# An attention stage over eight batches: one block with running counters in place of a block and a barrier for each phase

**Profiler page.** How to read it: one execution, slowest core, us unless ns; L and a number is a source line. 1 busy time by engine, 2 the same in 40 slices (tenths; PEclk the granted TensorE clock), 3 DMA queues, 4 the chain that set the end, 5 groups by cost and what they waited for, 6 DMA issues and landing times. The chain is left out here.

```text
span 3095.6 us, 33516 instructions
## 1 busy us (share of the span) xinstructions
PE 2447.5 (79%) x9976; PEld 1171.3 (38%) x9976; DVE 1900.7 (61%) x3089; ACT 1252.5 (40%) x2028; POOL 1385.1 (45%) x795
## 2 busy tenths in 40 slices
PE   5899899986489999955777778687787545999994
PEld 3334444433245555521222222232222113555552
DVE  3778788885433223222898889888888954322324
ACT  1455555554322222224646455564655423222220
POOL 2112222212235555404657565765757622555552
PEclk8899999998689999966989989898988866999997
DMA  3432233330631111123033130403213026211114
GB/s 85 62 45 49 44 55 48 49 44 8 241 146 44 44 45 45 38 89 95 22 97 75 51 96 31 112 21 105 72 34 86 24 92 249 74 45 45 43 43 180
DMA packets 139892, 222.39 MB, mean 72 GB/s; under 512 B 19940, under 2 KB 102756, under 8 KB 135620
## 3 DMA queue, kind: packets, MB, share of 16 engines
q1 hardware_dynamic: 119816, 178.58, 22.5%
q0 software_dynamic: 13632, 37.24, 3.8%
q10 hardware_dynamic: 6272, 4.46, 0.5%
HBM read 117.20 MB, written 44.04 MB: 52 GB/s over the span
## 5 line engine op out<-in xcount | busy, mean ns | idle before, releaser
L1084 DVE TENSOR_TENSOR_SCAN mamba_state<-mamba_decay,mamba_drive 128x512 f32<-128x512 f32 x512 | 597.1, 1208 | 188.5 <-PEq L63 91.2
L932 POOL TENSOR_TENSOR mamba_drive<-mamba_dtx,mamba_b_bc 128x2048 f32<-128x2048 f32 x128 | 579.4, 4531 | 257.2 <-DVE mamba_state L1084 235.1
L1750 PE MATMUL moe_h<-moe_w_all,moe_xs_t 128*128 x1136 | 538.4, 597 | 12.7 <-SPq L1656 12.7
L1011 ACT ACTIVATE mamba_decay<-mamba_dt,mamba_a_neg 128x512 f32<-128x512 f32 x512 | 350.2, 689 | 384.7 <-DVE mamba_state L1084 384.3
L408 ACT ACTIVATE att_probs<-att_st 128x512 f32<-128x512 f32 x512 | 290.8, 598 | 264.8 <-PE att_st L616 129.7
L464 DVE TENSOR_REDUCE att_negmax<-att_ring 128x1 f32<-128x512 f32 x512 | 338.2, 685 | 77.3 <-PE att_ring L591 69.6
L1164 PE MATMUL mamba_ya<-mamba_state,mamba_fold 128*64 128x512 f32 x1024 | 289.7, 696 | 97.1 <-DVE mamba_state L1091 90.6
L1680 POOL TENSOR_TENSOR moe_hid<-moe_up,moe_sil 128x512 f32<-128x512 f32 x142 | 179.3, 1263 | 342.5 <-issue 314.4
L1091 DVE TENSOR_TENSOR mamba_state<-mamba_state,mamba_cb 128x1024 f32<-128x1024 f32 x256 | 305.1, 1197 | 2.5 <-PE mamba_cb L1157 2.5
L1767 PE MATMUL moe_opx<-moe_w_all,moe_hid_t 128*128 x1136 | 282.3, 392 | 1.5 <-ACT moe_hid_t L1700 1.5
L1767 PEld LDWEIGHTS moe_opx<-moe_w_all,moe_hid_t 128*128 128x128 f32 x1136 | 204.8, 190 | 133.5 <-issue 112.0
(11 more groups left out here) (251 smaller groups left out, 3299.9 us busy)
## 6 DMA issues: line engine op xcount, KB each, us to landing
moe_w_all<-in_w_all SPq DMA_DIRECT2D x16, 1536.0 KB, 15.6
mamba_dt<-mamba_padded SPq DMA_DIRECT2D x32, 512.0 KB, 7.8
mamba_dtx<-mamba_expert_rows SPq DMA_DIRECT2D x32, 512.0 KB, 8.7
mamba_b_bc<-b_rows SPq DMA_DIRECT2D x128, 128.0 KB, 2.9
att_q<-att_part SPq DMA_DIRECT2D x96, 128.0 KB, 4.9
att_k<-att_part SPq DMA_DIRECT2D x96, 128.0 KB, 5.2
moe_b_all<-in_b_all SPq DMA_DIRECT2D x16, 640.0 KB, 16.7
moe_x_rows<-x_rows SPq DMA_DIRECT2D x8, 1024.0 KB, 9.8
```

The costliest lines, as they stand in the source:

```text
L932: nc.gpsimd.tensor_tensor(drive[:, m % 2, :, :], unit_of(source["dtx2"], m), over_blocks(b_bc[:, p % 2, :]), ALU.mult).then_inc(t["drive_r ...
L1011: nc.scalar.activation(decay[:, k % 2, :], source["dt2"][:, m % 2, i, :], ACT.Exp, scale=a_neg[:, m % 2, i, m // 2 % NP:m // 2 % NP + 1]). ...
L1084: nc.vector.tensor_tensor_scan(state[:, n % NSLOT, i, :], decay[:, k % 2, :], drive[:, n % 2, i, :], 0.0, ALU.mult, ALU.add).then_inc(t["s ...
L1750: last = nc.tensor.matmul(out[:, i % 2, :], xs_t[:, i % 2, c, :], w_all[:, bass.ds(e * WE + at + c * HID, HID)], start=(c == 0), stop=(c = ...
```

**Timings so far.**

| what | before |
|---|---|
| median of 3 runs | 3095.54 us (3091.67 to 3104.21) |
| profiled execution: time | 3097.42 us |
| profiled execution: span | 3095.6 us |
| granted TensorE clock, mean | 0.901 |
| attention: first transposed score of a core | 101.6 us |
| attention: last transposed score of a core | 744.5 us |
| x load of phases 1 to 7: first and last | 50.4 us and 518.8 us |
| PE / DVE / ACT busy over the whole span | 2447.5 / 1900.7 / 1252.5 us |

**Reference program.**

```python
x = x + 0.5 * _L0_ffn_ref(_layernorm(x, axis=-1), L0_ffn_w_freq_real, L0_ffn_w_freq_imag, L0_ffn_bias)
x = x + _L0_attn_ref(_layernorm(x, axis=-1), L0_attn_Wq, ..., L0_attn_beta)
x = x + 0.5 * _L0_ffn_ref(_layernorm(x, axis=-1), L0_ffn_w_freq_real, L0_ffn_w_freq_imag, L0_ffn_bias)

def _L0_attn_ref(x, Wq, bq, Wk, bk, Wv, bv, Wo, bo, gamma, beta):
    h = x + _positional_encoding(s, d, x.dtype)[None, :, :]
    q, k, v = (h @ Wq + bq), (h @ Wk + bk), (h @ Wv + bv)      # each split into 16 heads
    scores = jnp.einsum('bshd,bthd->bhst', q, k) / np.sqrt(DH)
    attn = jax.nn.softmax(scores, axis=-1)
    out = jnp.einsum('bhst,bthd->bshd', attn, v).reshape(b, s, d) @ Wo + bo
    y = h + out
    return (y - mean) * rsqrt(var + 1e-05) * gamma + beta
```

**Modification.** All 11 phases become one block. A plan, made ahead, gives each phase what every semaphore has reached at its start, and waits are made for that value plus the count in the phase; nothing is cleared and no barrier is left until the stage ends. The loop is gone: every phase has instructions of its own. What the barriers had ordered is now ordered by waits: the x load waits for the readers of x0, the stacks for the cores' score products, the rounded parts for the stacks that read them, and so on. The last products with v of a batch go into units 0 and 2 of the next phase, the copy of their outputs into unit 3, their transpose and normalisation into unit 6; the first two transposed scores of a batch go into the last two units of the phase before. The store of the output rows is issued after the next phase's x load, and its landing is waited for where its buffer is written again, and at the end of the stage.

```diff
-        def phase(cur, other, core=True, prologue=True, ahead_row=None, last_row=None):
+        class Phase:
...
+                if epilogue:
+                    self.turned[TURN_AT] = NG * cores - 1
...
+            def at(self, name, n=0):
+
+                return self.since[name] + n
...
+        plan, since, outputs = [], {}, {}
+        for number in range(NB + 3):
+            ph = Phase(number, {n: since[n] for n in since}, number - 2, min(max(number - 2, 0), NB), since["ring_done"] if since else 0, outputs)
...
+        with nc.Block() as block:
+
+            @block.sync
+            def _(sp):
+                for i, ph in enumerate(plan):
+                    at = ph.at
+                    if ph.ahead:
+                        if i:
+
+                            sp.wait_ge(t["norm_ready"], plan[i - 1].at("norm_ready", TT))
+                            sp.wait_ge(t["x0b_ready"], at("x0b_ready"))
+                        row = (ph.batch + 2) * S
+                        sp.dma_start(x0[:, :, :], token_major(x_d[row:row + S, :])).then_inc(t["x_loaded"], 16)
+                    if i and plan[i - 1].epilogue:
+                        row = (ph.batch - 2) * S
+                        sp.wait_ge(t["out_ready"], at("out_ready"))
+                        sp.dma_start(token_major(x_out_d[row:row + S, :]), out[:, :, :]).then_inc(t["x_stored"], 16)
+                    if ph.prologue:
...
+                        if ph.cores:
+                            sp.wait_ge(t["st_done"], UNITS * ph.cores)
...
-                    if prologue:
-                        sp.wait_ge(t["stacked1"], 16 * 2 * NPIECE)
-                        sp.wait_ge(nm_placed[0], 32)
-                    if epilogue:
-                        sp.wait_ge(t["x_stored"], 16)
...
 (ScalarE)
-                            if u > GU and u % GU == HG - 1:
-                                copy_outputs(u // GU - 1)
+                        if u % GU == HG - 1 and (core if u > GU else epilogue):
+                            copy_outputs(NG * ph.cores + u // GU - 1)
...
-                    if core:
-                        copy_outputs(NG - 1)
...
 (VectorE)
-                    if epilogue:
-                        normalise(NG - 1, -1)
...
 (TensorE)
                         if n == 0:
-                            pe.wait_ge(t["stacked0"], 16 * 2 * NPIECE)
+                            pe.wait_ge(t["stacked0"], at("stacked0", 16 * 2 * NPIECE))
+                        if n == UNITS // DC:
+                            pe.wait_ge(t["stacked1"], at("stacked1"))
...
                         for c in steps(u, (1, 1)):
+                            if c == 0:
+                                pe.wait_ge(t["h_ready"], at("h_ready"))
                             transpose_tokens(h, "h", c)
...
-                    if core:
-                        scores_t(0)
-                        scores_t(1)
-                    if epilogue:
-                        transpose_out(NG - 1, -1)
                     for u in range(UNITS):
                         if core and u + 2 < UNITS:
-                            scores_t(u + 2)
-                        if has_score(u):
+                            scores_t(cur, UNITS * ph.cores + u + 2)
+                        if ph.next_core and u + 2 >= UNITS:
+                            scores_t(other, UNITS * ph.cores + u + 2 if core else u + 2 - UNITS)
+                        if ph.has_score(u):
                             score(u)
...
-                        if core and u >= PV_AT and u % HG == PV_AT % HG:
-                            weighted_values((u - PV_AT) // HG, 0)
-                        if core and u >= PV_HALF and u % HG == PV_HALF % HG:
-                            weighted_values((u - PV_HALF) // HG, 1)
-                    if core:
-                        weighted_values(QUADS - 1, 0)
-                        weighted_values(QUADS - 1, 1)
-
-            end_turn(nc, t)
-
-        even, odd = rows
-        phase(None, None, core=False, prologue=False, ahead_row=0)
-        phase(odd, even, core=False, ahead_row=S)
-        phase(even, odd, ahead_row=2 * S)
-        with nc.Fori(0, (NB - 4) // 2) as r:
-            phase(odd, even, ahead_row=r * (2 * S) + 3 * S, last_row=r * (2 * S))
-            phase(even, odd, ahead_row=r * (2 * S) + 4 * S, last_row=r * (2 * S) + S)
-        phase(odd, even, ahead_row=(NB - 1) * S, last_row=(NB - 4) * S)
-        phase(even, odd, last_row=(NB - 3) * S)
-        phase(odd, even, prologue=False, last_row=(NB - 2) * S)
-        phase(even, odd, core=False, prologue=False, last_row=(NB - 1) * S)
+                        for half, first in enumerate((PV_AT, PV_HALF)):
+                            if u % HG != first % HG:
+                                continue
+                            if u >= first and core:
+                                if u == PV_AT:
+                                    pe.wait_ge(t["tok_used"], at("tok_used"))
+                                weighted_values(cur, QUADS * ph.cores + (u - first) // HG, half)
+                            if u < first and epilogue:
+                                weighted_values(other, QUADS * ph.cores - (first - u + HG - 1) // HG, half)
+
+        end_turn(nc, t)
```

More of the change, by code:

```diff
@@ L255, in attention_stage @@
         q_piece, k_piece = (0, 0, 1, 1, 0, 2), (0, 1, 0, 1, 2, 0)
+        even, odd = rows
         def bc(row):
@@ new lines, in steps, with __init__, has_score, before @@
+        def steps(u, places):
+            return [i for i, at in enumerate(places) if at == u]
+        class Phase:
+            def __init__(self, number, since, batch, cores, entered, outputs):
+                self.cur, self.other = (even, odd) if number % 2 == 0 else (odd, even)
+                self.batch = batch
+                self.cores = cores
+                self.since = since
+                self.ahead, self.prologue = 0 <= batch + 2 < NB, 0 <= batch + 1 < NB
+                self.core, self.epilogue = 0 <= batch < NB, 0 <= batch - 1 < NB
+                self.next_core = self.prologue
+                ahead, epilogue, prologue, core = self.ahead, self.epilogue, self.prologue, self.core
+                self.present = {"h": prologue, "o": epilogue, "x0": ahead, "x2": epilogue,
+                                "v": prologue, "wo": epilogue, "mix_ahead": ahead, "mix_last": epilogue,
+                                "norm_x0": ahead, "norm_y": epilogue, "norm_x2": epilogue, "norm_x1": ahead}
+                self.complete = {GU * g + GU - LEAD: g for g in range(1, NG)} if core else {}
+                if prologue:
+                    self.complete[UNITS + GU - LEAD] = 0
+                self.placed_to = {u: i + 1 for i, u in enumerate(sorted(self.complete))}
+                self.turned = {GU * (g + 1) + TURN_AT: NG * cores + g for g in range(NG - 1)} if core else {}
+                if epilogue:
+                    self.turned[TURN_AT] = NG * cores - 1
+                entries = []
+                for u in range(UNITS):
+                    entries += ([("scores", u)] * self.has_score(u) + [("maxima", u)] * (u in self.complete)
+                                + [("outputs", u)] * (u in self.turned))
+                self.entry = {e: entered + i + 1 for i, e in enumerate(entries)}
+                outputs.update({g: self.entry[("outputs", u)] for u, g in self.turned.items()})
+                self.output_entry = outputs
+                norms, projections = 2 * ahead + 2 * epilogue, 2 * (prologue + 2 * epilogue + ahead)
+                self.made = {"x_loaded": 16 * ahead, "x_stored": 16 * epilogue, "var_ready": norms, "rstd_ready": norms,
+                             "x0b_ready": ahead, "out_base_ready": epilogue, "hb_taken": 2 * epilogue, "x1b_taken": epilogue,
+                             "normed_y": TT * epilogue, "x2_base": epilogue, "renewed": 2 * prologue,
+                             "norm_ready": TT * (2 * ahead + epilogue), "x1_ready": 2 * ahead, "out_ready": 2 * epilogue, "h_ready": ahead,
+                             "tr_done": projections, "xt_ready": projections, "tok_done": projections, "tok_used": projections,
+                             "qk_done": 2 * DC * prologue, "qk_in": 2 * DC * prologue, "hi_ready": 2 * prologue,
+                             "mid_ready": 2 * prologue, "lo_ready": 2 * DC * prologue,
+                             "stacked0": 16 * 2 * NPIECE * prologue, "stacked1": 16 * 2 * NPIECE * prologue,
+                             "ring_done": len(entries), "ring_used": len(entries), "nm_ready": 2 * len(self.complete),
+                             **{f"nm_placed{g}": 32 * (g in self.complete.values()) for g in range(NG)}}
+            def has_score(self, u):
+                return self.prologue if u + LEAD >= UNITS else self.core
+            def before(self, kind, name):
+                order = {"transposed": ("h", "o", "x0", "x2"), "projected": ("v", "wo", "mix_ahead", "mix_last"),
```

(155 more changed lines are left out.)

92 lines of the change are left out of this document (51 added, 41 removed).

**After the run.** The kernel now needs 0.63% less time.

The changed kernel takes 3077.65 us in the median of 7 runs (3072.95 to 3084.1), the kernel before 3097.61 us in 7 runs (3091.67 to 3104.21). The ratio is 0.9937 with a 95% interval of 0.9923 to 0.995, a gain of 20 us. 3040 us had been forecast.

The account below looks back on a forecast made before the run. TensorE was taken to bound each phase, with idle time only at seams. Savings of 44 us, 6 us, 3.4 us and about 4 us at each of two start seams made 61; less 6, 55: 3040 us, range 3024 to 3060.

Parts of the forecast that it names:

- TensorE sets the pace within a phase: Attention stage, 188 to 264 us: TensorE busy 73.3 of 76.0 us at full clock, VectorE close behind at 67.0 us.
- a seam behind a stored batch costs TensorE 5.7 us, six times over: Six seams between cores after a phase storing output rows: 5.7 us TensorE idle plus 1.7 us clock each, 44 us.
- 4 us of this gap were the landing of the stored rows: Seam with a store: about 4 us of the gap waits for the store's landing, the rest draining, barrier and refilling.
- every seam costs 1.7 us more by a reduced granted clock: Behind the seam TensorE runs at granted clock 0.61 for 4.3 us, costing 1.7 us more, counted at seams between cores.
- the seam's work moves into the next units and costs nothing new: Seams between phases: barrier, landing wait and draining go; the products stay and move into the next units.
- deduction of 6 us for such waits: New in-order waits, such as for h of the next batch at unit 1, take back perhaps 6 us.
- The start: The two seams of the start, ruled by chains of latency, give about 4 us each by estimate.
- The seam without a store: Seam after a phase that stores no output rows: gives 1.7 us idle plus 1.7 us clock, 3.4 us.
- The end: The seam behind the last core, whose chain of waits stays: gives say 6 us.
- The strongest way to the other side: In-order waits stall all engines, for instance about 9 us in each of eight phases, ending at 3112 us; slower: 0.02.

Follow-up runs that it names:

- the drained form: Changed kernel with the last products with v and the last output copy put back to the end of their own phase: 3077.12 us, ratio 0.9938 to the kernel before.

**Why the prediction was right in its direction and wrong in its size.**

The main cause of the measured outcome: the seams between batches had little to give. At six of the seven seams between cores TensorE stood idle only 1.56 to 1.87 us, and most of that was taken back by a new wait of 1.14 us in the same place. A phase with neither the loop's back edge nor a reduced clock is as long after the change (81.9 us) as before it (81.7 to 82.0). The gain of 20 us comes from elsewhere. In the two profiled executions it is 7.1 us from three of the four periods of the hardware loop (4.1 us of it idle time at its one back edge, most of the rest reduced clock), 3.4 us at the start, 2.7 us in the first period, 1.3 us in the seventh, and 3.6 us behind the last core less 1.7 us in it; some 3 us more lie in unchanged code.

Point by point:

- That TensorE sets the pace within a phase held. It is busy 77.9 of 81.8 us in a phase with neither back edge nor reduced clock before and 78.2 of 81.9 us after, and this period fell from 81.9 to 80.8 us when one wait of TensorE of 1.14 us was taken away. The Trainium skill, "Perfetto Trace Analysis", section "Identifying the Most-Contended Engine", warns that matmul busy time is no good measure of how far a kernel is from its limit. The traces agree: 16 products with v in one run took 1.07 us, two runs of 8 took 0.64 us each, so the same work counts as 1.07 or 1.28 us busy.
- That a seam behind a stored batch costs TensorE 5.7 us, six times over, is the step that failed. It was to give 44 us with the clock's share; the six periods that end in these seams gained 8.3 us in all. One seam with a store was read, and it was the back edge of the loop, the worst of all. The others are the 1.6 to 1.9 us above; the right sum of idle time over the seven seams is 15.5 us, where 5.7 us each and the 1.7 us of the one without a store had made 36.
- That 4 us of this gap were the landing of the stored rows failed too. The store lands 2.9 us after its issue, before the last output copy starts. With the loop written out and landing wait and barrier kept, the gap fell from 5.67 to 1.57 us. So the back edge itself costs 4.1 us, and the trace had it: TensorE's compare-and-branch at the loop's end took 3.87 us, against 0.05 to 0.07 us on the other engines, and 0.08 us on TensorE where the loop is left. The timeline had a sign of it: this gap is ended by "issue", 3.6 us after SyncE had passed the barrier and issued its load, where the gaps of all other seams are ended by "PEq", TensorE's sequencer at the barrier. In the 7 us from 349 us seven packets of instructions were moved by DMA, and none in the same stretch with the loop written out; whose instructions they were is not shown. Beside this stands what the Trainium skill gives in "Advanced Engine Details and Errata", section "ISA Cache": 128 KB on TensorE, where 16 KB hold 256 instructions. By an estimate from that page TensorE's cache holds 2048 instructions, and the loop's body of two phases has about 2070 matmuls and weight loads, waits not counted, so its beginning may have had to be fetched again. The packets agree with that, but no run separates the fetch from the rest of the branch: a loop with a shorter body would.
- That every seam costs 1.7 us more by a reduced granted clock failed. It was read behind one seam (0.61 for 4.3 us). Of the seven seams only that one and the back edge have it: the periods behind them ran at 0.98, with 1.2 and 1.7 us more of busy time, and the two behind the second turn's inner seam and the loop's exit at 1.00. With the loop written out it was gone at both.
- That the seam's work moves into the next units and costs nothing new was off: the first eight units went from 8.0 to 11.0 us. Of the 3.0 us, 1.7 us are TensorE's work moved there and cost nothing new; 1.14 us is a collision of three ScalarE copies in one unit; with two of them moved one unit ahead that period fell from 81.9 to 80.8 us. The deduction of 6 us for such waits was about right (six seams of 1.14 us, 6.8 us in all), but it was taken from a sum that was more than twice too large.
- The start was over-sized: the two seams there were to give about 4 us each, 8 us in all, and up to the first exp 3.4 us were measured, and 5.7 us with the last products and their copy put back to the end of their phase, which leaves the start as it is. The seam without a store was to give 3.4 us, and the period that ends in it gained 2.7 us.
- The end was over-sized too: 6 us were forecast behind the last core. The trace has 3.6 us there, less 1.7 us of tail now in that core's first units, and even the 3.6 us are not shown to be the change's: the changed kernel had a granted clock of 0.74 in this stretch against 0.68 before, and the same end code took 42.5 us at 0.68 (with the copies of h one unit earlier), against 43.1 us before.
- The strongest way to the other side, stalls of 9 us in each phase, didn't come: no stall at a seam is longer than 1.14 us, but for one of 1.71 us ahead of the first.

**What to carry to other kernels.**

Read every seam before multiplying one: a gap at a loop's back edge or beside a clock drop is not the gap of straight code. A label that differs from that of the other seams ("issue" here, the sequencer elsewhere) is a reason to read the sequencer's own instructions, the branch above all. A gap that is taken away is not yet time that is won: here 1.6 us of drain went, 1.14 us of another wait came, and the period stayed the same; even without that wait the drained form cost only 0.5 us more (81.3 against 80.8 us). So the period of a whole phase is the number to compare. When work is moved into the units of the next phase, look for the unit in which another engine now has several pieces in a row that the bound engine waits for, and move one of them by a unit.

**What the runs showed of the hardware.**

- The back edge of a hardware loop whose body is two phases cost TensorE 5.67 us idle, against 1.57 us at the same barrier in straight code; the seams inside the two turns cost 1.57 us each, the loop's entry 1.71 us and its exit 1.87 us. The compare-and-branch of the back edge took 3.87 us on TensorE and 45 to 72 ns on the other four engines; at the exit TensorE's took 79 ns.
- A barrier of all engines with its clearing of semaphores cost little here: a period from one batch to the next took 81.7 us with it, 81.3 us without it, with the same drain, and with two transposed scores issued ahead besides.
